# One flag branch in front of TensorE's instruction stream, and seven chunks of it written out without a loop

## What was changed

The flags of the four layers become two: one for the first layer, used for the first chunk's first layer alone, and one over all pieces of all weights. TensorE tests the first before that layer and the second once, before all that follows. Behind the second, `every_chunk(False)` (short weights) writes its seven pipelined chunks out one after the other, and `every_chunk(True)` (the general path) keeps a loop. The end of a chunk is moved so that the first three hidden tiles of the next one (`layer_1_head`) stand at the end of `chunk`; the order of TensorE's instructions on either path stays what it was. The other engines keep their loops; SyncE's tests of the flags read the new two.

```diff
+        FLAG_PIECES = [[n for n, piece in enumerate(pieces) if piece[0] in LAYERS[0]],
+                       list(range(len(pieces)))]
...
-            def either(flag, pieces):
-
-                with pe.If_eq(flag, 0):
-                    pieces(False)
-                with pe.Else():
-                    pieces(True)
...
             def sum_low_sums(stage):
-                for g in FLAG_STAGES[stage]:
-                    mine = [n for n, piece in enumerate(pieces) if piece[0] in LAYERS[g]]
...
+                mine = FLAG_PIECES[stage]
+                wait_summed(pe, mine[-1] + 1)
+                for n in mine:
+                    last = pe.matmul(flag_psum[stage][0:1, stage:stage + 1], ones[:, :],
+                                     low_sum[:, n:n + 1], start=n == mine[0], stop=n == mine[-1])
                 last.then_inc(low_sum_psum, 1)
...
+            def layer_0(a, full):
+                pe.wait_ge(fT_lo_set, DT * a + DT)
+                for o in range(HT):
+                    if o == 1:
+                        pe.wait_ge(ff_read, TT * a + TT)
+                    first_layer(a, o, full)
+                    if isinstance(a, int) and a == 0 and o == LAST_SUMS:
+                        sum_low_sums(1)
+
+
+            HEAD = 3
+
+            def layer_1_head(f, full):
+                for o in range(HEAD):
+                    hidden(f, 1, o, full)
+
+            def chunk(f, a, full):
+                for o in range(HEAD, 4):
+                    hidden(f, 1, o, full)
+                if a is None:
...
+                    return
+                transposes(a, "x", xT_psum)
+                hidden(f, 1, 4, full)
+                queries(a)
...
+                for o in range(4, HT):
+                    hidden(f, 2, o, full)
+                transposes(a, "mid", fT_psum)
+                for j in range(TT):
+                    last_layer(f, j, full)
+                layer_0(a, full)
+                layer_1_head(a, full)
...
-                else:
-                    either(flags[1], layer_1)
-                    either(flags[2], layer_2)
-                    if a is not None:
-                        transposes(a, "mid", fT_psum)
-                    either(flags[3], layer_3)
-                if a is not None:
-                    pe.wait_ge(fT_lo_set, DT * a + DT)
-                    either(flags[0], layer_0)
-                if f is None:
-                    read_flags(pe, flags, 1)
-                    wait_rounded(pe, len(pieces))
+            def every_chunk(full):
+                layer_1_head(0, full)
+                if full:
+                    with pe.Fori(0, CHUNKS - 1) as i:
+                        chunk(i, i + 1, full)
                 else:
+                    for f in range(CHUNKS - 1):
+                        chunk(f, f + 1, full)
+                chunk(CHUNKS - 1, None, full)
 
             pe.wait_ge(const_set, 7)
             keep_clock_up(14)
-            run(pe, body)
+            first_attention()
+            wait_rounded(pe, EARLY)
+            with pe.If_eq(first_flag, 0):
+                layer_0(0, False)
+            with pe.Else():
+                layer_0(0, True)
+            read_flag(pe, any_flag, 1)
+            wait_rounded(pe, len(pieces))
+            with pe.If_eq(any_flag, 0):
+                every_chunk(False)
+            with pe.Else():
+                every_chunk(True)
```

More of the change, by code:

```diff
@@ L118, in sandwich_kernel @@
     low_sum = place("low_sum", len(pieces))[0]
-    low_flag = place("low_flag", len(LAYERS))[0]
+    low_flag = place("low_flag", 2)[0]
     NORMS = ["x", "att", "mid", "out"]
@@ L164, in sandwich_kernel @@
         w_tile_loaded = [sem(f"w_tile{g}_loaded") for g in range(len(LAYERS))]
+        first_w_tile_loaded = sem("first_w_tile_loaded")
         const_set, dense_hi_set, dense_lo_set = sem("const_set"), sem("dense_hi_set"), sem("dense_lo_set")
@@ L205, in run, with read_flag @@
             body(CHUNKS - 1, None)
-        FLAG_STAGES = [range(0, 1), range(1, len(LAYERS))]
+        FLAG_PIECES = [[n for n, piece in enumerate(pieces) if piece[0] in LAYERS[0]],
+                       list(range(len(pieces)))]
         flag_psum = [main[0], side[2]]
         LAST_SUMS = HT - 3
-        def read_flags(eng, flags, stage):
+        def read_flag(eng, flag, stage):
             eng.wait_ge(low_flag_set, stage + 1)
-            for g in FLAG_STAGES[stage]:
-                eng.reg_load(flags[g], low_flag[0:1, g:g + 1].bitcast(i32))
+            eng.reg_load(flag, low_flag[0:1, stage:stage + 1].bitcast(i32))
         def wait_piece(eng, n):
@@ L264, in _, with weight_tiles @@
                 sp.dma_start(piece_slot(n), src[:, c:c + PIECE]).then_inc(piece_loaded[slot_of(n)], 16)
-            flags = [sp.alloc_register(f"sp_low_{g}") for g in range(len(LAYERS))]
-            def weight_tiles(g, f, wait_for_place, layout):
-                with sp.If_ne(flags[g], 0):
+            first_flag, any_flag = sp.alloc_register("sp_low_first"), sp.alloc_register("sp_low_any")
+            def weight_tiles(g, f, wait_for_place, layout, flag, loaded):
+                with sp.If_ne(flag, 0):
                     wait_for_place()
@@ L281, in weight_tiles @@
                         for dst, src in layout(n):
-                            sp.dma_start(dst, src).then_inc(w_tile_loaded[g], 16)
+                            sp.dma_start(dst, src).then_inc(loaded, 16)
             def columns(src, n):
@@ L298, in free @@
                         sp.wait_ge(fT_psum, DT * a + DT)
-                weight_tiles(0, a, free, layout)
+                if f is None:
+                    weight_tiles(0, a, free, layout, first_flag, first_w_tile_loaded)
+                else:
+                    weight_tiles(0, a, free, layout, any_flag, w_tile_loaded[0])
             def weight_tiles_123(f, a):
@@ L309, in free @@
                             sp.wait_ge(hid_psum[1], HT * f + HT)
-                    weight_tiles(g, f, free, layout)
+                    weight_tiles(g, f, free, layout, any_flag, w_tile_loaded[g])
                 def layout(n):
@@ L318, in free @@
                         sp.wait_ge(fT_psum, DT * a + DT)
-                weight_tiles(3, f, free, layout)
-            read_flags(sp, flags, 0)
+                weight_tiles(3, f, free, layout, any_flag, w_tile_loaded[3])
+            read_flag(sp, first_flag, 0)
             weight_tiles_0(0, None)
-            read_flags(sp, flags, 1)
+            read_flag(sp, any_flag, 1)
             with sp.Fori(0, CHUNKS - 1) as i:
@@ L434, in set_flags @@
                 act.wait_ge(low_sum_psum, stage + 1)
-                some = slice(FLAG_STAGES[stage].start, FLAG_STAGES[stage].stop)
+                some = slice(stage, stage + 1)
                 act.activation(low_flag[0:1, some], flag_psum[stage][0:1, some], ACT.Copy
@@ L845, in first_layer @@
             def first_layer(f, o, full):
-                if full:
-                    pe.wait_ge(w_tile_loaded[0], 32 * (HT * f + o + 1))
+                if full and isinstance(f, int) and f == 0:
+                    pe.wait_ge(first_w_tile_loaded, 32 * (o + 1))
+                elif full:
+                    pe.wait_ge(w_tile_loaded[0], 32 * (HT * (f - 1) + o + 1))
                 for part, name, done in ((0, "w1", gate_psum), (1, "w2", lin_psum)):
@@ L908, in last_layer @@
                 last.then_inc(ff_psum, 1)
-            def either(flag, pieces):
-                with pe.If_eq(flag, 0):
-                    pieces(False)
-                with pe.Else():
-                    pieces(True)
-            flags = [pe.alloc_register(f"pe_low_{g}") for g in range(len(LAYERS))]
-            def sum_low_sums(stage):
-                for g in FLAG_STAGES[stage]:
-                    mine = [n for n, piece in enumerate(pieces) if piece[0] in LAYERS[g]]
[L922 to L925, removed]
-                last.then_inc(low_sum_psum, 1)
@@ L928, in body @@
-            def body(f, a):
-                def layer_0(full):
-                    for o in range(HT):
[L931 to L947, removed]
-                    if f is None:
[L949 to L984, removed]
@@ new lines, in _ @@
+            first_flag, any_flag = pe.alloc_register("pe_low_first"), pe.alloc_register("pe_low_any")
+            def sum_low_sums(stage):
+                mine = FLAG_PIECES[stage]
[3 more added lines that the diff above has]
+                                     low_sum[:, n:n + 1], start=n == mine[0], stop=n == mine[-1])
+                last.then_inc(low_sum_psum, 1)
@@ L985, in layer_3 @@
+            def chunk(f, a, full):
[3 more added lines that the diff above has]
+                    for o in range(4, HT):
+                        hidden(f, 1, o, full)
+                    for o in range(HT):
+                        hidden(f, 2, o, full)
                     for j in range(TT):
                         last_layer(f, j, full)
[L988 to L994, removed]
```

(64 more changed lines are left out.)

## The program it belongs to

```python
def layernorm(x, eps=1e-5):
    return (x - mean(x)) / sqrt(var(x) + eps)

def attn(x, qk, ov):
    scores = einsum('bsd,de,bte->bst', x, qk, x) / 16
    return einsum('bst,btd,de->bse', softmax(causal(scores)), x, ov)

def ffn(x):                      # w1, w2: 1024x256, h1, h2: 1024x1024, w3: 256x1024
    h = silu(x @ w1.T * s1) * (x @ w2.T * s2)
    h = gelu(h @ h1.T * sh1)
    h = gelu(h @ h2.T * sh2)
    return h @ w3.T * s3

x = x + layernorm(attn(layernorm(x)))      # x: 8 x 512 x 256
x = x + layernorm(ffn(layernorm(x)))
```

## The kernel as it stood

| | |
|---|---|
| measured, median of 3 | 850.7 us (850.14 to 852.12) |
| span of the profiled execution | 850.3 us |
| TensorE busy (PE) | 804.5 us, 95%, 4102 matmuls |
| VectorE busy (DVE) | 469.6 us, 55% |
| ScalarE busy (ACT) | 331.3 us, 39% |
| GpSimd busy (POOL) | 87.2 us, 10% |
| chain that ended last | PE 87%, DVE 5%, issue 4%, ACT 2%, DMA 1% |
| start of the first matmul of a loop turn (two turns) | 466.09 us, 671.38 us |
| start of the last matmul before it | 461.36 us, 667.09 us |
| instruction queue q8 | 100 packets, 1.64 MB |

### Profiler output for the unedited kernel

One profiled execution on the slowest core, in us unless ns is written; L12 is line 12 of the kernel. 1 busy time (PEld: TensorE's weight loads), 2 busy tenths in 40 slices (PEclk: granted clock), 3 DMA queues, 4 the chain that ended last, 5 costly groups with the idle time before them and its releaser, 6 DMA issues.

```text
span 850.3 us, 11229 instructions
## 1 busy us (share of the span) xinstructions
PE 804.5 (95%) x4102; PEld 682.9 (80%) x4102; DVE 469.6 (55%) x1157; ACT 331.3 (39%) x498; POOL 87.2 (10%) x109
## 2 busy tenths in 40 slices
PE   8799999899998999999997999989999899999995
PEld 7678888688886888778886888868888688888785
DVE  5875375553765447653467445575465653756324
ACT  5672614326142352424425253252533426234110
POOL 3200010200112001200012000020010200102000
PEclk9899999999999999999999999999999899999998
DMA  9520000100001000010001000010000100000000
GB/s 346 205 77 0 3 1 3 52 1 2 2 2 52 1 2 2 3 51 2 2 4 36 17 2 2 3 52 0 3 1 3 52 0 3 1 3 27 2 1 27
DMA packets 10730, 22.28 MB, mean 26 GB/s; under 512 B 640, under 2 KB 8960, under 8 KB 9216
## 3 DMA queue, kind: packets, MB, share of 16 engines
q1 hardware_dynamic: 10624, 20.60, 6.8%
HBM read 16.40 MB, written 4.19 MB: 24 GB/s over the span
## 4 chain that ended last, share of the span: by engine, by line
PE 87%; DVE 5%; issue 4%; ACT 2%; DMA 1%; SPq 0%; POOLq 0%; DVEq 0%; POOL 0%
PE main L884 56%; PE main L860 9%; PE side L905 4%; PE side L766 4%; PE side L768 4%; PE side L767 4%; PE main L905 3%; PE side L788 2%; DVE hid_lo L511 2%; DMA stage<-in_w 1%; DVE gated L566 1%; PE side L831 1%; PE main L780 1%; DVE y_tok L539 1%; ACT gated L390 0%
## 5 line engine op out<-in xcount | busy, mean ns | idle before, releaser
L884 PE MATMUL main<-hid_hi,w 128*128 128x512 f32 x1024 | 409.5, 400 | 25.2 <-issue 25.2
L884 PE MATMUL main<-hid_lo,w 128*128 128x512 f32 x1024 | 405.5, 396 | 1.4 <-DVE hid_lo L511 1.4
L884 PEld LDWEIGHTS main<-hid_hi,w 128*128 128x128 f32 x1024 | 196.3, 192 | 73.9 <-issue 34.1
L405 ACT ACTIVATE hid_new<-main,scales 128x512 f32<-128x512 f32 x128 | 88.3, 690 | 365.5 <-PE main L884 365.1
L884 PEld LDWEIGHTS main<-hid_lo,w 128*128 128x128 f32 x1024 | 196.2, 192 | 39.8 <-DVE hid_lo L511 0.2
L576 DVE CAST hid_hi<-hid_new 128x512 fp32r<-128x512 f32 x128 | 54.9, 429 | 281.1 <-ACT hid_new L405 280.2
L860 PE MATMUL main<-fT_hi,w 128*128 128x512 f32 x256 | 99.9, 390 | 0.1
L860 PE MATMUL main<-fT_lo,w 128*128 128x512 f32 x256 | 99.7, 390 | 0.0
L511 DVE TENSOR_TENSOR hid_lo<-hid_new,hid_hi 128x512 fp32r<-128x512 f32 x128 | 88.7, 693 | 4.4
L390 ACT ACTIVATE gated<-main,scales 128x512 f32<-128x512 f32 x64 | 44.0, 688 | 71.4 <-PE main L860 71.4
L566 DVE SCALAR_TENSOR_TENSOR gated<-main,scales,gated 128x512 f32<-128x512 f32 x64 | 47.8, 747 | 19.1 <-PE main L860 18.0
(11 more groups left out here) (103 smaller groups left out, 1009.3 us busy)
## 6 DMA issues: line engine op xcount, KB each, us to landing
stage<-in_h SPq DMA_DIRECT2D x8, 1024.0 KB, 14.4
x_tok<-in_x SPq DMA_DIRECT2D x8, 512.0 KB, 4.1
out<-y_tok SPq DMA_DIRECT2D x7, 512.0 KB, 3.0
stage<-in_w SPq DMA_DIRECT2D x3, 1024.0 KB, 8.2
out<-y_tok SPq DMA_DIRECT2D x2, 256.0 KB, 2.1
dense_raw<-in_qk SPq DMA_DIRECT2D x1, 256.0 KB, 3.7
dense_raw<-in_ov SPq DMA_DIRECT2D x1, 256.0 KB, 4.9
w_scale<-in_w_scale SPq DMA_DIRECT2D x1, 128.0 KB, 6.2
```

The lines of the kernel that those rows point to most:

```text
L405: act.activation(col(hid_new, o % 2), main[o % 4][:, :], ACT.Gelu, scale=scales[:, (n + 1) * HT + o:(n + 1) * HT + o + 1]).then_inc(gelu_s ...
L884: last = pe.matmul(main[o % 4][:, :], w_tile(f"h{n}", k, o * P, P), x, start=start, stop=stop)
```

## A guess before measuring

The prediction took TensorE's instruction stream as the bound. From 850.7 us it took off 39 us of idle time and low clock and added back 4, giving 815.7; it predicted 815.5 us, 8 in 10 between 808 and 826.

## Measured

The kernel now needs 5.1% less time.

The changed kernel takes 806.6 us (806.24 to 806.84) beside 850.4 us for the kernel before in the same session: a ratio of 0.9486, 95% interval 0.9464 to 0.9508, or 43.9 us less. The forecast of 815.5 us (808 to 826) had the direction and missed the time by 9 us; the measured time lies under the range.

What follows compares the result with a forecast made beforehand.

Steps and rivals of the forecast that it cites:

- 28.0 us of unexplained idle time: TensorE idle with nothing to release it: 25.2 us ahead of the hidden layers' matmuls, 2.8 us ahead of the last layer's.
- six jumps back to the start of the loop: Between TensorE's seven turns: each jump idles it, 4.34 us at the one read closely; straight code removes them.
- Writing out the chunks: Straight code for TensorE's short-weight path was to remove the jumps back and those over long alternatives, 39 us in all.
- The time given back: VectorE's own jump back, no longer hidden, makes TensorE wait 0.5 to 1 us per turn, some 4 us over six.
- The sum: Total removed on TensorE: 28.0 us idle plus 11 us of low clock, 39 us in all.
- 11 us of low clock: Slow matmuls on TensorE behind the jumps back: 5 x 1.6 + 3 us, to be removed.
- 2.8 us gap of the last chunk: Idle time ahead of the last layer on TensorE, taken for one jump over a long alternative; 2.8 us to be removed.
- The way to the other side: Run-once code reaches TensorE too slowly or long branches cost more to enter: gaps every few tiles, say 860 us; slower 0.03.

## Afterwards

### Why the prediction was right in its direction and wrong in its time

**The place of the loss was right, the cause given for it was not.** The prediction read 28.0 us of unexplained idle time off TensorE and put most of it on six jumps back to the start of the loop, of up to 4.3 us each, with low clock behind them. The trace of the kernel before has those gaps: 24.6 us of spacing at the six boundaries and 11.1 us of low clock behind them, and they are gone. But a jump back costs nothing by itself. With the changed kernel's one flag branch kept and the short-weight chunks put back into a loop of seven turns, its jump at the old place, the kernel took 806.3 us, against 806.6 us for the changed kernel. The main cause is that the loop held the general path's code beside the short one. A turn's code then did not stay in TensorE: 12 to 14 packets of 16 KB were fetched in every turn, and at the jump back the engine started nothing for about 4 us (4.34 us idle at 461.8 us, 3.90 at 667). Two runs show it from both sides. With the old loop, its four flags and its if/else pairs as they were, but one tiny product in place of each general path, the kernel took 806.8 us and fetched 9 packets in all. With 45 products in each of those paths, none of which ever runs, it took 842.2 us, fetched 9 packets per turn, and had its gaps of 3.9 to 4.3 us back. Why that much code no longer stays is only in part known: one skipped path of 900 products did no harm, and the turn with four of 45 had been reckoned to fit. The limit may be a number of blocks, or lie in the way the four jumps spread over them; no run parts the two.

**Writing out the chunks: it was not what brought the time.** The prediction gave it the whole saving from the jumps. It is a remedy only where the general paths stay in between: the kernel before with nothing but its seven turns written out took 813.3 us, 38.1 us under the kernel before of its session. One flag branch ahead of a loop, with nothing written out, took 806.3 us, 45.1 us under it. Both together, the changed kernel, took 806.6 us.

**The time given back: 4 us forecast, none came.** The step was that VectorE's and ScalarE's own jumps back, hidden before, would cost as much as TensorE's and make TensorE wait 0.5 to 1 us per turn for the normalised tokens. In the changed kernel ScalarE goes on 0.02 us behind its last instruction of a turn (155.55 to 155.57), and VectorE, done at 156.89, takes up the first hidden tile at 157.59, 0.03 us after ScalarE has it ready. The tokens end at 167.32 and the transposes start at 167.58; TensorE waits for nothing between 60 and 790 us. This step carried the same fault as the first: it took the jump for the cost. Their loops are also short, as ScalarE runs 498 instructions in the whole kernel and VectorE 1157; that this is why they go on at once was not tried.

**The sum was about 5 us too small.** It had 28.0 us of idle time and 11 us of low clock, 39 in all. The starts of the matmuls give 53.4 us of extra spacing before and 8.4 after, 45 less. The 11 us of low clock at the boundaries was right (11.1). Left out were the low clock behind the 2.8 us gap of the last chunk (1.5 us), a wait of 1.4 us in that chunk whose row named VectorE and which the kernel after does not have, and small extra spacings in the turns, some 4 us of which 1.6 stood in the 28.0. The gap of 2.8 us itself, which the prediction took for a jump over a long general path, is gone too. The 4 us that did not come back and these 5 us are the 9 us by which the time was missed.

**The way to the other side did not come.** Straight code was to starve TensorE, with a time near 860 us. It fetched about four blocks per chunk, one in some 24 us, and no gap showed in 730 us.

### What to carry to other kernels

When an engine idles for about 4 us with nothing to release it, and always at one place of a loop, count the instruction packets of one turn: none meant here that the turn was kept (no packet from 155 to 667 us, 806.3 us), the same 9 to 14 in every turn that it was fetched anew (842.2 to 891.7 us). Test a rare case once, ahead of the loop, and give it a loop of its own, rather than an if/else in every turn; that alone gave all of the 44 us here. Writing the loop out, which left 7.0 us here with the rare paths still in it, is worth trying where that can't be done. The code of paths that never run can be part of the price of the loop that they stand in: 35.4 us with four of 45 products here, and nothing with one of 900.

### What the runs showed of the hardware that was not expected

- TensorE keeps more than the block that it runs: a turn of some four blocks of 16 KB was fetched once and run seven times, with no packet from 155 to 667 us and no gap at its jumps.
- One skipped path of 900 products in such a turn cost nothing (806.8 us, 14 packets in all), while four of 45 products each, a fifth of it in sum, made every turn fetch 9 packets and cost 35.4 us.
- The jump back in a turn that was fetched anew was worth 3.9 to 4.5 us of spacing. With 75 products in each skipped path it was 6.9 to 7.7 us, which reads as two such waits in a row. Further into a turn most of it was hidden: the kernel before fetched 12 to 14 packets a turn and showed gaps over 1 us at one place of it only.
- Behind each gap of about 4 us the granted clock stood at the lower of its two levels (0.50 of full speed from 466.3 to 469.3 us, beside 1.00 from 470 to 471) for some 7 to 14 matmuls, with starts 0.43 us apart where they are 0.23 at full clock. This added 1.4 to 3.0 us to each gap.
